# Attention on TensorE: products with V ahead of the maxima in each step

**Profile.** One profiled execution on the slowest core, in us unless ns is written; L12 is line 12 of the kernel. 1 busy time (PEld: TensorE's weight loads), 2 busy tenths in 40 slices (PEclk: granted clock), 3 DMA queues, 4 the chain that ended last, 5 costly groups with the idle time before them and its releaser, 6 DMA issues.

```text
span 1826.6 us, 41849 instructions
## 1 busy us (share of the span) xinstructions
PE 1611.4 (88%) x15412; PEld 909.6 (50%) x15413; DVE 1219.9 (67%) x1722; ACT 905.8 (50%) x1489; POOL 523.7 (29%) x331
## 2 busy tenths in 40 slices
PE   1688888879849999999899999899999998789998
PEld 0244444434435465565554555554566555545565
DVE  7788888851636688887454888584788886546300
ACT  5467777710231378778412676511677878121100
POOL 0044444450045022122430112344121112647300
PEclk9799999989959999999999999999999999889999
DMA  3000000010132000000110000002100000121000
GB/s 107 1 1 0 0 0 0 0 63 0 50 108 70 1 3 2 2 3 2 47 52 0 3 2 3 25 25 79 30 2 2 2 3 2 70 79 46 30 22 28
DMA packets 15906, 44.04 MB, mean 24 GB/s; under 512 B 3374, under 2 KB 3624, under 8 KB 13077
## 3 DMA queue, kind: packets, MB, share of 16 engines
q1 hardware_dynamic: 14769, 41.74, 6.7%
q10 hardware_dynamic: 996, 0.29, 0.1%
HBM read 34.35 MB, written 7.68 MB: 23 GB/s over the span
## 4 chain that ended last, share of the span: by engine, by line
PE 68%; DVE 15%; issue 8%; ACT 4%; DMA 2%; POOL 1%; DVEq 1%; ACTq 0%; SPq 0%; POOLq 0%
PE PS L734 16%; PE PS L767 9%; PE PS L834 7%; PE PS L851 6%; PE PS L701 4%; PE PS L749 4%; PE PS L718 4%; PE PS L910 4%; PE PS L703 4%; DVE arena L1322 4%; DVE arena L1438 3%; PE PS L914 2%; PE PS L912 2%; ACT arena L1108 2%; PE PS L836 2%
## 5 line engine op out<-in xcount | busy, mean ns | idle before, releaser
L734 PE MATMUL PS<-arena 128*128 128x512 f16 (+1 forms) x1728 | 315.3, 345 | 34.5 <-POOLq L518 20.0
L1438 DVE TENSOR_REDUCE arena<-PS 128x2 f32<-128x1024 f32 (+7 forms) x316 | 313.3, 998 | 32.6 <-PE PS L851 25.2
L574 POOL TENSOR_TENSOR arena<-arena 128x708 f16<-128x708 f32 (+9 forms) x81 | 136.4, 1684 | 673.5 <-ACT arena L1108 673.5
L1099 ACT ACTIVATE arena<-PS 128x1024 f32<-128x1024 f32 (+4 forms) x324 | 266.7, 823 | 113.0 <-PE PS L836 82.4
L1428 DVE TENSOR_TENSOR arena<-arena 128x708 f16<-128x708 f32 (+7 forms) x243 | 239.7, 987 | 61.6 <-ACT arena L1108 59.0
L1108 ACT ACTIVATE arena<-arena 128x1024 f16<-128x1024 f32 (+4 forms) x324 | 275.4, 851 | 0.0
L1322 DVE TENSOR_SCALAR arena<-iota,arena 125x500 f16<-125x500 f16 x450 | 236.0, 592 | 49.1 <-issue 38.0
L734 PEld LDWEIGHTS PS<-arena 128*128 x1728 | 170.2, 99 | 179.2 <-issue 44.7
L910 PEld LDWEIGHTS PS<-arena 128*128 128x128 f16 (+1 forms) x2040 | 183.1, 97 | 122.1 <-issue 90.6
L910 PE MATMUL PS<-arena 128*128 128x65 f16 (+1 forms) x2040 | 220.2, 195 | 25.0 <-DVE arena L1473 13.8
L834 PE MATMUL PS<-arena 64*128 64x354 f16 (+8 forms) x1944 | 218.4, 330 | 2.3 <-ACT arena L1116 2.1
(11 more groups left out here) (210 smaller groups left out, 1901.7 us busy)
## 6 DMA issues: line engine op xcount, KB each, us to landing
arena<-in_x SPq DMA_DIRECT2D x2, 2500.0 KB
x_spill<-arena SPq DMA_DIRECT2D x2, 2500.0 KB
arena<-x_spill SPq DMA_DIRECT2D x2, 2500.0 KB
arena<-in_tm_w SPq DMA_DIRECT2D x4, 1024.0 KB, 4.8
arena<-in_up_w SPq DMA_DIRECT2D x4, 1024.0 KB, 4.8
arena<-in_dn_w SPq DMA_DIRECT2D x4, 1024.0 KB, 4.9
arena<-in_sp_w SPq DMA_DIRECT2D x3, 1024.0 KB, 4.9
arena<-in_cr_w SPq DMA_DIRECT2D x3, 1024.0 KB, 4.8
```

Of the source, the lines that this page charges most:

```text
L734: last = mm_(PS[:, b * ACC + s:b * ACC + e], w[:, k, ds(m * 128, 128)], v[:, k, s:e], start=(k == 0 and i == 0), stop=(k == KD - 1 and i = ...
L1099: a_(e32[u % 3][0:rows_, :, 0:e - s], PS[0:rows_, at:at + 1024].rearrange("p (h c) -> p h c", h=2)[:, :, 0:e - s], ACT.Exp).then_inc(S["ex ...
L1438: v.tensor_reduce(part_max[g % 2][0:rows_, :, t - CHUNKS[c][0], r], PS[0:rows_, at0:at0 + 1024].rearrange("p (h c) -> p h c", h=2)[:, :, 0 ...
```

**Starting point.**

| what | value |
|---|---|
| time, median of 3 | 1829.58 us (1829.02 to 1831.13) |
| the profiled execution, its own time | 1828.37 us |
| its span | 1826.6 us |
| PE busy | 1611.4 us (88%) |
| DVE busy | 1219.9 us (67%) |
| ACT busy | 905.8 us (50%) |
| POOL busy | 523.7 us (29%) |
| L1438, maxima on DVE | 316 instructions, 998 ns each |
| L1428, low halves on DVE | 243 instructions, 987 ns each |
| L574, low halves on POOL | 81 instructions, 1684 ns each |

**Reference program.**

```python
q, k, v = ...                                   # (1, 1250, 8, 64) each
att = jax.nn.softmax(jnp.einsum('bthd,bshd->bhts', q, k), axis=-1)   # the second one with a causal mask
o = jnp.einsum('bhts,bshd->bthd', att, v).reshape(B, T, D)
```

**Change tried.** PE's loop over the steps ran scores, the step's maxima, products with V, then the turns (N and O). It now runs scores, products with V, and then all items, which are sorted with the maxima first. No other engine's program differs.

```diff
                     if s_ < len(units):
                         scores(s_)
-                    for it in here:
-                        if it[0] == "M":
-                            item(*it)
                     if s_ == LAG:
                         pe.wait_ge(accT_free, TBASE[name] + QN + 2)
                     if LAG <= s_ < len(units) + LAG:
                         values(s_ - LAG)
                     for it in here:
-                        if it[0] != "M":
-                            item(*it)
+                        item(*it)
```

**Outcome.** Slower: a run takes 2.5% more time than it did.

The kernel takes 1874.6 us (median of 4 runs, 1874.12 to 1875.93) against 1829.3 us before (1828.96 to 1831.13): 1.0247 times as long, with a 95% interval of 1.0229 to 1.0264. It is 45.3 us slower. The span of the profiled execution is 1872.8 us against 1826.6 us.

The account below looks back on a forecast made before the run. The prediction took PE to bound the kernel where the change acts. It summed 1829.6 us, 36 us at the turns and 12 us for late low halves to 1878 us, 8 in 10 between 1848 and 1905.

Parts of the forecast that it names:

- The direction: For the whole kernel: slower, with chance 0.88; faster 0.06, within 0.2% 0.06.
- the main term: At the 33 turns between groups, PE's values wait near 1.5 us for DVE's division against 0.42 before: 36 us.
- the maxima no longer cover the wait: At each turn, scores (0.61 us) and maxima (0.65 us) ran while values waited; afterwards only the scores do.
- DVE must first reduce a maximum that PE now makes last in its step: At each turn, DVE takes that maximum before dividing; from there to the divided output about 2.1 us.
- an idle DVE: At the turns, DVE was taken to need about 0.1 us to start on the late maximum.
- Low halves: In other steps, values come about 0.6 us earlier and meet late low halves of POOL and DVE more often: 12 us.
- what it moves is cover: On PE, the change adds and removes no instruction and moves only work that fills waits; no size given.

**Why the time came near the forecast, and which terms of it did not.**

**The direction and the main term.** The forecast was 1878 us, and 1874.6 us were measured. It said that PE bounds the attentions, and that the loss sits at the 33 turns from one group to the next, where values wait for DVE's division of the old accumulators. That is the main cause: of the 45.3 us, 31.9 us fell on these 33 steps, and PE's wait for the division grew from 13.8 to 45.5 us. The forecast had 36 us: 1.1 us at each of 33 turns. Measured were 1.06 us on average, but at 30 turns: the last turn of each attention has no maxima in its step and did not grow.

**The mechanism of that term.** The forecast gave two reasons: the maxima no longer cover the wait, and DVE must first reduce a maximum that PE now makes last in its step, so that the division starts late. Both show, but the second reaches further than the forecast had it. With the maxima put ahead of values again in the turn steps alone the kernel took 1858.8 us, and the turn steps were 14.8 us longer than before instead of 31.9: cover came back, though the division started as late as with the change. With PE left in the new order, but DVE dividing ahead of that maximum, it took 1849.06 us, and the turn steps were 2.9 us longer. The times below run from the start of a group's last values, to the reciprocal that begins the division and to the next group's values; the first two columns are one turn, the eighth of the first attention:

| kernel | to the reciprocal | to the next group's values | to the reciprocal, mean of 33 turns |
|---|---|---|---|
| before | 1.08 us | 2.07 us | 1.25 us |
| after | 2.32 us | 3.31 us | 2.19 us |
| after, maxima first in the turn step | 2.32 us | 3.31 us | 2.19 us |
| after, maxima first in it and in the step before | 1.84 us | 2.83 us | 1.61 us |
| after, division ahead of the maximum on DVE | 1.46 us | 2.45 us | 1.27 us |

The second column is the first plus 0.99 us each time: once values wait, only DVE's start counts, and DVE takes its work in the order of its program. The Trainium skill says that VectorE's queue is strictly first in, first out ("TensorE: Matmul & The Clock Gate", Architectural detail). The trace agrees: after the change the accumulators were complete near 818.7 us, but the reciprocal ran at 820.29, behind a reduction that began at 819.42.

The forecast let an idle DVE wait for the one maximum that PE makes last. At 22 of the 28 turns where a maximum's reduction stands right ahead of the division, DVE went into that reduction without idle time: it was still at work from the steps before, whose maxima come late too. It fits this that the old order in the turn step and the one before it brought the mean start to 1.61 us only, and not to 1.25.

**Low halves, over-sized.** The forecast added 12 us because values come earlier and meet low halves that are late. PE's waits for low halves did grow, for POOL's from 5.8 to 11.1 us and for DVE's from 4.3 to 6.3 us, but by 7.3 us. The maxima's wait of 4.2 us for a bank pair went away, and one of scores for 2.6 us came in. The steps that are neither turns between groups nor hold maxima beside an N or O item grew by 5.1 us in net. No run changed the low halves alone, so how much of the 5.1 us they are is not shown.

**A term missed.** The forecast took PE's own work as unchanged, "what it moves is cover". PE's busy time grew by 9.0 us (1611.4 to 1620.4). The 42 steps that hold maxima and also an N or O item (transposes of a group's maxima or output) grew by 8.3 us, about 0.2 us each: there scores and maxima (64 contracted rows) no longer stand side by side, nor values and the N or O item (128). With the division ahead on DVE the kernel was 18.9 us over the kernel before (1849.06 us); with these 42 steps in the old order as well it was 11.8 us over it (1840.77 us). So the sum came out close partly by luck: two terms too large (36 for 31.9, 12 for 5.1 us) and one left out (8.3 us) nearly cancelled.

**What stays open.** The last 11.8 us between 1840.77 and 1828.96 us were not taken apart by a run. In the profile of that kernel the attentions are 10.3 us longer than before: 5.9 us in the steps of neither kind, 2.9 us at the turns between groups, 1.5 us in the 42 steps. PE's waits for low halves are 7.8 us longer there than before, and the one for the division 1.6 us (15.4 against 13.8).

**What to carry to other kernels.**

An engine that waits for a result waits for all that the producer's program puts ahead of it. Before work is moved later on one engine, look which instructions of the others stand behind that work in their queues: here maxima that PE began 0.74 us later in their step (1.35 us after its scores instead of 0.61, at one turn) held up a division behind them, and moving the division in DVE's program gave back 29.0 of 31.9 us at the turns. On PE the order also had a price of its own where matmuls that contract 64 and 128 rows alternate, about 0.2 us in each of 42 steps; keep those of a kind together.

**What the runs showed of the hardware that was not expected.**

A change between matmuls of 64 and of 128 contracted rows cost about 0.09 us: in one step the next matmul started 0.31 us after the last scores instead of 0.22, and 0.12 us after the last values instead of 0.03. Over the three attentions, with all widths together and where PE did not wait, the medians are 0.25 us from scores to values in the changed kernel against 0.16 us from scores to maxima before, and 0.13 us from values to maxima against 0.03 us from values to an N or O item. The two kinds differ in more than the rows (in width, for one), and no run separated these. The Trainium skill says that changing the tiling mode drains TensorE ("TensorEngine Tiling (Array Packing)", Key Properties). The trace would agree, with 0.09 us for each change, if matmuls of 64 rows count as such a mode, which no run here shows.

The granted clock fell after waits of about 2 us in one kernel. With the old order only in the 42 steps that hold maxima beside an N or O item, a wait of 2.04 us at a turn of the causal attention was followed by granted clocks of 0.54 and 0.61 in the two stretches of 2 us that began at 1034 us, which is the 1.2 GHz level (0.50) for most of them, and in the steps of the three such falls the time grew by 4.3 us. In the changed kernel a wait of the same 2.04 us at the same turn was followed by a clock of 1.00, so what else decides it was not found.
